# An attention and mixture kernel: scores of two groups moved up in the order of work, and one product moved ahead of a gate

## The chip, the cores and the metric

One core of a Trainium2 chip. The metric is the device time of one launch in microseconds (us). The kernel before takes 646.14 us (median of 3 runs, 645.95 to 647.18).

## What is computed

32 independent sequences of 128 tokens with 128 features go through four residual layers, all in float32:

```
x = x + lora(x)                    # rank 16, matrices chosen per sequence, + embedding
x = x + attention(x, side)         # 16 heads of 8; keys from x (masked by length) plus one self key from side
x = x + e*w0 + s0*w1 + s1*w2       # layer 2: expert by label, 2 shared; w = softmax(relu(first token outputs @ g1) @ g2)
x = x + eo*g0 + s0*g1 + s1*g2 + s2*g3   # layer 3: two experts mixed, 3 shared; gate as above, from 4 outputs
```

Every expert and shared part is `relu(x @ wi) @ wo` with 512 hidden features.

## The kernel before, in words

The 32 sequences are 8 groups of 4. For one group the two mixture layers are 32 *units* (four for each of 8 outputs): units 0 to 3 are the expert of layer 2, 4 to 11 its two shared parts, 12 to 19 the two experts of layer 3, 20 to 31 its three shared parts. A unit has a first product (`f1`: `x @ wi`, TensorE), a relu (ScalarE, and for shared units a low half by VectorE, since shared products run as three passes of high and low parts) and a second product (`f2`). Attention of the next group runs between the units.

The order is written out by hand. A table maps a place (a unit number, with quarters) to a list of steps. `among_units` writes all steps out: `f1` of unit u; steps at u - 0.25 and at u; `f2` of unit u - 1; steps at u + 0.5 (at units 11 and 12 `f2` 10 and 11 come before the steps at 11). A step is written with a letter for its group, relative to the walk: `p` the next one, `a` the walk's own, `f` the one before, `l` two before. `walk` calls, for every engine, the handler of that engine for each step that it has one for; so a step's place sets its place in each engine's stream, SP's queue of transfers too. There are nine walks: START is walk 0, SECOND walk 1, then FIRST_SCORES with STEADY for walk 2, SCORES with STEADY for walks 3 to 7, and LAST for walk 8. All are unrolled.

Steps that the change and the prediction touch, with the line of their instruction:

- `S b` (TensorE, L841): scores of sequence b (0 to 3) of the group, queries on partitions, 16 row-tiled products, only used for the row maxima. S 0 waits for the stacked keys and queries, which SP's step `stack` loads (the last three transfers at L598), later ones for the maxima of the one before (`dve_max`), since all four use the same four banks. `M k` (VectorE, L1467): maxima of half the heads, two M for each S.
- `mexp` (ScalarE, L1213) spreads the maxima, `mt` transposes them (TensorE, L869) and VectorE combines them with the self score (L1474); `mrow` (SP, L604) puts them as a row into the stacked queries. `self_sub` (GpSimd, L714) and `self_w` (ScalarE and GpSimd) make the self weight.
- `E b` (TensorE, L924): transposed scores with the maxima subtracted, after `mrow` (E 0) or after both exponentials of the E before it (E 2 after X 3); `X k` (ScalarE, L1177): exponentials, two for each E; `AV b` (TensorE, L942): weighted values. `fin`, `rec`, `att`, `wo`: the end of attention.
- `proj_v 1` (TensorE, L822): values of the keys, copied by ScalarE, then spread by GpSimd.
- `hid 0`, `logit 0` (TensorE, L1047, L1080), `soft 0`, `mix2`: the gate of layer 2. hid waits for ScalarE's copy of the output of unit 11 (L1255); VectorE makes a small product, logit sums it, VectorE and ScalarE do the softmax and VectorE mixes in 12 instructions (L1579). Unit 12's first product needs the first five of them. `hid 1` and so on are the gate of layer 3, `mix3` its mixing on GpSimd.
- Expert units: first product L992, second L1025. Shared units and projections: L750, L751, L755; low half on VectorE L1532.
- `load` (SP, L627): the input of the next group, 256 KB. `lora1` is its first reader. Refills of the ring of expert weights are part of `f1` on SP (L623). `high_w 4` and `split_w 4` split a shared weight once.

Of the kernel before, what the change touches and what calls it, by code (L numbers as in the profile page):

```python
# [71 lines left out]
def p(name, k=0):  # L72

    return 1, name, k

def a(name, k=0):

    return 0, name, k

def f(name, k=0):

    return -1, name, k

def l(name, k=0):

    return -2, name, k

def among_units(steps_at, started=0):

    steps = []
    for u in range(UNITS):
        if u >= started:
            steps.append(f("f1", u))
        steps += steps_at.get(u - 0.25, [])
        if u == L3_FIRST - 1:  # L100
            steps += [f("f2", u - 1), f("f2", u)]
        steps += steps_at.get(u, [])
        if u not in (0, L3_FIRST - 1, L3_FIRST):
            steps.append(f("f2", u - 1))
        steps += steps_at.get(u + 0.5, [])
    return steps + [f("f2", UNITS - 1)]

def join(*maps):

    return {u / 4: [s for m in maps for s in m.get(u / 4, [])] for u in range(4 * UNITS)}

def heads(step, name):
# [17 lines left out]
         p("lora1"), p("pad")]  # L132

SECOND = among_units(join(
    {0: [f("split2")], 1.5: [a("lora2"), a("split_s")], 2: [a("split_x")], 2.5: [a("proj"), a("proj_v", 0), p("load")],
     3: [a("k_high"), a("q_high"), a("k_low"), a("q_low"), a("save")], 3.5: [a("stack")], 4: [a("self")], 4.5: [f("high_w", 2)],
     5: [f("split_w", 2)], 6.5: [f("high_w", 3)], 7: [f("split_w", 3)], 8.5: [a("proj_v", 1)], 10: [a("S", 0), a("M", 0)], 10.5: [a("M", 1)],
     11: [f("hid", 0), f("logit", 0), a("S", 1), f("soft", 0), f("mix2"), a("M", 2)], 12: [a("M", 3)],
     12.5: [a("S", 2), a("M", 4)], 13: [a("M", 5)], 13.5: [f("high_w", 4)], 14: [a("S", 3), f("split3"), a("M", 6)], 14.5: [a("M", 7)],
     15: [a("mexp")], 15.75: [a("mt"), a("mrow")], 16: [a("self_sub")],  # L140
     16.75: [a("self_w")], 17: [a("E", 0), a("X", 0), f("split_w", 4)], 17.5: [a("X", 1)],
     18.5: [a("E", 1), a("X", 2)], 19: [a("AV", 0), a("X", 3)],
     20.5: [a("E", 2), a("X", 4)], 21: [a("AV", 1), a("X", 5)], 21.5: [a("fin", 0), a("E", 3), a("X", 6)],
     22: [a("rec", 0), a("rec", 1), a("X", 7)], 22.5: [a("AV", 2)], 23: [a("att", 0)], 23.5: [a("AV", 3), a("fin", 1)],
     24.5: [a("rec", 2), a("rec", 3)], 25: [a("att", 1), p("load_s"), p("lora1"), p("pad")], 26: [a("wo")],
     26.5: [p("lora2")], 27: [p("split_x"), p("split_s")],
     28: [p("proj"), p("proj_v", 0), p("k_high"), p("q_high"), p("k_low"), p("q_low")],
     28.5: [p("proj_v", 1), p("save")], 30: [p("self"), p("stack")]}), started=2)

FIRST_SCORES = {  # L150
    0: [f("split2")], 1.5: [l("hid", 1), a("S", 0), a("M", 0)], 2: [l("logit", 1), l("soft", 1), a("M", 1)],
    2.5: [a("S", 1), a("M", 2)], 3: [a("M", 3)], 3.5: [a("S", 2), a("M", 4), l("mix3", 0)],
    4: [a("M", 5)], 4.5: [l("mix3", 1)], 5: [a("S", 3), a("M", 6)], 5.5: [a("M", 7), l("mix3", 2)],
    6.5: [a("mexp"), l("mix3", 3)], 7: [a("mt"), a("mrow")], 7.5: [a("self_sub")]}

SCORES = {
    0: [f("split2"), a("M", 1)], 0.5: [a("S", 1), a("M", 2)], 1: [a("M", 3)], 1.5: [l("hid", 1), a("S", 2), a("M", 4)],
# [4 lines left out]
STEADY = {  # L162
     9: [a("E", 0), a("X", 0), a("X", 1)], 9.5: [a("self_w")],
     10.5: [a("E", 1), a("X", 2)], 10.75: [a("X", 3)],
     11: [f("hid", 0), a("E", 2), a("X", 4), f("logit", 0), f("soft", 0), a("X", 5), a("AV", 0), a("AV", 1), f("mix2"),
          a("E", 3), a("X", 6)],
     12: [p("load"), a("X", 7), a("fin", 0)], 13: [f("split3")], 14: [a("AV", 2)], 14.5: [a("rec", 0), a("rec", 1)],
     15.5: [a("AV", 3), a("att", 0)], 16.5: [a("fin", 1)], 17: [a("rec", 2)], 17.5: [a("rec", 3)],
# [1534 lines left out]
```

## Time and profile before

| | |
|---|---|
| median of 3 runs | 646.14 us |
| the profiled execution | 642.94 us |
| its span | 641.2 us |
| TensorE products busy | 607.1 us, 95% |
| VectorE busy | 385.8 us, 60% |
| ScalarE busy | 328.1 us, 51% |
| GpSimd busy | 139.7 us, 22% |
| mean granted TensorE clock | 0.975 |

Times in the profile are microseconds from the start of the span. In it walk 1 lasts from about 43 to 137.6, walk 2 starts at 137.6, and each later walk takes about 73 us. A busy TensorE is not one at its peak, as the ends of matmuls are modelled; the distance between starts is the better measure.

### The profile page before, as it was taken

To read this page: it belongs to the slowest core of one execution; us is meant where nothing else is said; L and a number is where in the kernel's file an instruction comes from. 1 tells how busy PE (TensorE), PEld (TensorE's weight loads), DVE (VectorE), ACT (ScalarE), POOL (GpSimd) and SP (SyncE) were. 2 spreads that over 40 slices of the span, in tenths; PEclk is the share of its full clock that TensorE was granted. 3 is DMA by queue.
4 is the path that set the end of the run, shared out by engine and by line. 5 is a ranking of instruction groups with operands and counts; after the bars stand their busy time and mean duration, and the time that the engine had idled before them with its cause. 6 is when DMAs were issued, how large, how long until landed. Compare 5 with 4: busy or idle time off the path is not lost.

```text
span 641.2 us, 13222 instructions
## 1 busy us (share of the span) xinstructions
PE 607.1 (95%) x4998; PEld 489.1 (76%) x4998; DVE 385.8 (60%) x790; ACT 328.1 (51%) x526; POOL 139.7 (22%) x201
## 2 busy tenths in 40 slices
PE   8969789998999999999999999999999999999996
PEld 6447577586787878878787887878797787988784
DVE  5986662947566655757475656657476665442426
ACT  3837337453636464464636466363745547353342
POOL 3411101026001070014301061013401160006000
PEclk8979979999899998999999999999999999999999
DMA  8055434053065132643155241643145240704200
GB/s 282 9 174 189 159 99 167 18 200 118 18 212 196 73 134 67 215 166 130 39 174 195 96 148 44 236 168 112 55 134 205 109 150 26 227 12 148 68 1 17
DMA packets 26284, 80.03 MB, mean 125 GB/s; under 512 B 4445, under 2 KB 4897, under 8 KB 24849
## 3 DMA queue, kind: packets, MB, share of 16 engines
q1 hardware_dynamic: 25356, 78.86, 35.4%
q8 instruction: 41, 0.67, 0.4%
q10 hardware_dynamic: 864, 0.32, 0.2%
q14 instruction: 23, 0.18, 0.1%
HBM read 69.47 MB, written 9.47 MB: 123 GB/s over the span
## 4 chain that ended last, share of the span: by engine, by line
PE 84%; DVE 11%; ACT 3%; issue 1%; DMA 1%; POOL 0%; DVEq 0%; POOLq 0%
PE banks L992 14%; PE banks L750 14%; PE banks L1025 13%; PE banks L755 13%; PE banks L751 12%; PE banks L942 4%; DVE m_nat L1467 3%; PE banks L924 2%; PE banks L841 2%; PE banks L1047 2%; PE banks L785 1%; DVE x L1579 1%; PE banks L822 1%; PE banks L791 1%; PE banks L955 1%
## 5 line engine op out<-in xcount | busy, mean ns | idle before, releaser
L1532 DVE SCALAR_TENSOR_TENSOR h_lo<-banks,h_hi 128x512 fp32r<-128x512 f32 x160 | 109.9, 689 | 130.5 <-ACT h_hi L1241 130.5
L1241 ACT ACTIVATE h_hi<-banks 128x512 fp32r<-128x512 f32 x160 | 95.4, 597 | 102.0 <-PE banks L755 97.6
L992 PE MATMUL banks<-x,ring 128*128 128x128 f32 x768 | 106.8, 286 | 5.2 <-DVE x L1579 3.6
L992 PEld LDWEIGHTS banks<-x,ring 128*128 128x128 f32 x768 | 96.2, 197 | 13.9 <-issue 5.7
L1025 PE MATMUL banks<-h_ex,ring 128*128 128x128 f32 x768 | 104.1, 279 | 0.0
L1025 PEld LDWEIGHTS banks<-h_ex,ring 128*128 128x128 f32 x768 | 95.2, 193 | 7.2 <-issue 2.9
L1467 DVE TENSOR_REDUCE m_nat<-banks 128x8 f32<-128x1024 f32 x64 | 76.5, 1218 | 17.9 <-PE banks L841 17.6
L1238 ACT ACTIVATE h_ex<-banks,wab_g 128x512 f32<-128x512 f32 x64 | 44.0, 687 | 79.8 <-PE banks L992 79.6
L1177 ACT ACTIVATE probs<-banks 128x1024 f32<-128x1024 f32 x64 | 64.3, 1023 | 22.3 <-PE banks L924 21.0
L750 PE MATMUL banks<-x_hi,sh_hi 128*128 128x512 f32 (+1 forms) x168 | 74.3, 442 | 0.0
L750 PE MATMUL banks<-h_hi,sh_hi 128*128 128x512 f32 x160 | 68.3, 427 | 0.1
L755 PE MATMUL banks<-h_lo,sh_hi 128*128 128x512 f32 x160 | 65.0, 406 | 2.5 <-DVE h_lo L1532 2.4
L755 PE MATMUL banks<-x_lo,sh_hi 128*128 128x512 f32 (+1 forms) x168 | 65.2, 388 | 0.0
L751 PE MATMUL banks<-x_hi,sh_lo 128*128 128x512 f32 (+1 forms) x168 | 65.0, 387 | 0.0
L751 PE MATMUL banks<-h_hi,sh_lo 128*128 128x512 f32 x160 | 63.1, 394 | 0.0
L725 POOL TENSOR_TENSOR kf<-s,k_self 128x256 f32<-128x256 f32 x16 | 11.6, 727 | 155.0 <-DVE k_self L1515 155.0
L1255 ACT ACTIVATE outs<-banks 128x512 f32<-128x512 f32 x54 | 32.3, 598 | 24.8 <-PE banks L755 13.6
L750 PEld LDWEIGHTS banks<-h_hi,sh_hi 128*128 128x128 f32 x160 | 30.1, 188 | 17.6 <-ACT h_hi L1241 7.1
L1241 ACT ACTIVATE h_ex<-banks 128x512 f32<-128x512 f32 x32 | 19.1, 597 | 46.6 <-PE banks L992 46.6
L755 PEld LDWEIGHTS banks<-h_lo,sh_hi 128*128 128x128 f32 x160 | 30.0, 188 | 16.5 <-DVE h_lo L1532 10.2
L750 PEld LDWEIGHTS banks<-x_hi,sh_hi 128*128 128x128 f32 x168 | 31.8, 189 | 8.6 <-issue 3.3
L942 PE MATMUL banks<-probs,vpad 128*32 128x128 f32 x1024 | 36.8, 294 | 0.8 <-ACT probs L1177 0.8
(192 smaller groups left out, 845.2 us busy)
## 6 DMA issues: line engine op xcount, KB each, us to landing
ring<-experts SPq DMA_DIRECT2D x96, 512.0 KB, 4.2
q_stack<-q_parts SPq DMA_DIRECT2D x21, 256.0 KB, 3.8
k_stack<-k_parts SPq DMA_DIRECT2D x7, 512.0 KB, 3.9
x<-xT SPq DMA_DIRECT2D x8, 256.0 KB, 2.8
s<-sT SPq DMA_DIRECT2D x8, 256.0 KB, 3.5
k_parts<-x_hi SPq DMA_DIRECT2D x7, 256.0 KB, 2.0
k_parts<-x_lo SPq DMA_DIRECT2D x7, 256.0 KB, 2.1
q_parts<-s_hi SPq DMA_DIRECT2D x7, 256.0 KB, 2.4
```

Source lines behind the costliest of these rows:

```text
L750: nc.tensor.matmul(out_ap, a_hi, b_hi, start=start, stop=False)
L751: nc.tensor.matmul(out_ap, a_lo, b_hi, start=False, stop=False)
L755: return nc.tensor.matmul(out_ap, a_hi, b_lo, start=False, stop=stop)
L942: last = nc.tensor.matmul(sums[rows, cols], vpad[:, b, g, jj], probs[:, b % 3, g, jj], start=(jj == 0), stop=(jj % 2 == 1), skip_group_che ...
L992: last = nc.tensor.matmul(bank[:, cc * P:cc * P + P], ring[:, n % RING, cc * P:cc * P + P], src, start=True, stop=True)
L1025: last = nc.tensor.matmul(bank[:, c * P:c * P + P], ring[:, n % RING, F + cc * P:F + cc * P + P], h_ex[:, u % 2, cc], start=(cc == 0 and o ...
L1177: nc.scalar.activation(probs[:, b % 3, two].rearrange("p g j t -> p g (j t)"), exp_banks(i, k), ACT.Exp).then_inc(act_exp, 1)
L1238: nc.scalar.activation(dst, bank_h[u % 2], ACT.Relu, scale=wab_g[:, o - SUMMED, c:c + 1]).then_inc(act_unit, 1)
L1241: nc.scalar.activation(dst, bank_h[u % 2], ACT.Relu).then_inc(act_unit, 1)
L1255: nc.scalar.activation(outs[:, TILE[o]].rearrange("p b t -> p (b t)"), out_bank(j, o), ACT.Copy).then_inc(act_out, 1)
L1467: nc.vector.tensor_reduce(m_nat[:, b, heads], scores(i, b)[:, 2 * half:2 * half + 2].rearrange("p g (j t) -> p (g j) t", j=J), AXX, ALU.ma ...
L1532: nc.vector.scalar_tensor_tensor(h_lo[:, u % 2], bank_h[u % 2], 0.0, h_hi[:, u % 2].bitcast(F32), ALU.max, ALU.subtract).then_inc(dve_lo, 1)
```

## The change

Three tables are edited and nothing else. In SECOND (walk 1) the scores start at 9 instead of 10 and nearly all that follows stands one unit earlier, to the end of the walk; S 1 comes before the gate instead of in it, `proj_v 1` goes from 8.5 into the gate's place, behind `soft 0`, and `load` of the next group goes from 2.5 to 18. In FIRST_SCORES (walk 2) S 0 goes to 0.75, with the rest moved up. In STEADY (walks 2 to 7) `E 2` goes in front of `hid 0`.

```diff
 SECOND = among_units(join(
-    ... 2.5: [a("proj"), a("proj_v", 0), p("load")],
+    ... 2.5: [a("proj"), a("proj_v", 0)],
-     5: [f("split_w", 2)], 6.5: [f("high_w", 3)], 7: [f("split_w", 3)], 8.5: [a("proj_v", 1)], 10: [a("S", 0), a("M", 0)], 10.5: [a("M", 1)],
-     11: [f("hid", 0), f("logit", 0), a("S", 1), f("soft", 0), f("mix2"), a("M", 2)], 12: [a("M", 3)],
-     12.5: [a("S", 2), a("M", 4)], 13: [a("M", 5)], 13.5: [f("high_w", 4)], 14: [a("S", 3), f("split3"), a("M", 6)], 14.5: [a("M", 7)],
-     15: [a("mexp")], 15.75: [a("mt"), a("mrow")], 16: [a("self_sub")],
-     16.75: [a("self_w")], 17: [a("E", 0), a("X", 0), f("split_w", 4)], 17.5: [a("X", 1)],
-     18.5: [a("E", 1), a("X", 2)], 19: [a("AV", 0), a("X", 3)],
+     5: [f("split_w", 2)], 6.5: [f("high_w", 3)], 7: [f("split_w", 3)], 9: [a("S", 0), a("M", 0)], 9.5: [a("M", 1)],
+     10.5: [a("S", 1), a("M", 2)],
+     11: [f("hid", 0), f("logit", 0), f("soft", 0), a("proj_v", 1), f("mix2"), a("M", 3)],
+     12: [a("S", 2), a("M", 4)], 12.5: [a("M", 5)], 13: [f("split3"), a("S", 3), a("M", 6)], 13.5: [a("M", 7)],
+     14: [a("mexp")], 14.5: [a("mt"), a("mrow")], 15: [a("self_sub"), f("high_w", 4)],
+     15.5: [a("self_w")], 16: [a("E", 0), a("X", 0)], 16.5: [a("X", 1)],
+     17.5: [a("E", 1), a("X", 2)], 18: [a("AV", 0), a("X", 3), f("split_w", 4), p("load")],
...
 FIRST_SCORES = {
-    0: [f("split2")], 1.5: [l("hid", 1), a("S", 0), a("M", 0)], 2: [l("logit", 1), l("soft", 1), a("M", 1)],
-    2.5: [a("S", 1), a("M", 2)], 3: [a("M", 3)], 3.5: [a("S", 2), a("M", 4), l("mix3", 0)],
-    4: [a("M", 5)], 4.5: [l("mix3", 1)], 5: [a("S", 3), a("M", 6)], 5.5: [a("M", 7), l("mix3", 2)],
-    6.5: [a("mexp"), l("mix3", 3)], 7: [a("mt"), a("mrow")], 7.5: [a("self_sub")]}
+    0: [f("split2")], 0.75: [a("S", 0), a("M", 0)], 1: [a("M", 1)], 1.5: [l("hid", 1), a("S", 1), a("M", 2)],
+    2: [l("logit", 1), l("soft", 1), a("M", 3)], 2.5: [a("S", 2), a("M", 4)], 3: [a("M", 5)],
+    3.5: [a("S", 3), a("M", 6), l("mix3", 0)], 4.5: [a("M", 7), l("mix3", 1)], 5.5: [a("mexp"), l("mix3", 2)],
+    6.5: [a("mt"), a("mrow"), l("mix3", 3)], 7.5: [a("self_sub")]}
 STEADY = {
-     11: [f("hid", 0), a("E", 2), a("X", 4), f("logit", 0), ...
+     11: [a("E", 2), f("hid", 0), a("X", 4), f("logit", 0), ...
```

All later places of SECOND (from 19.5 on) hold the same steps as before, each one unit earlier.

## Rows read from the trace of the kernel before

**Rows 1.** The page: the chain that ended last, by engine.

```profile
PE 84%; DVE 11%; ACT 3%; issue 1%; DMA 1%; POOL 0%; DVEq 0%; POOLq 0%
```

**Rows 2.** Timeline of TensorE, walk 1: start, length, line, operands, count, idle before.

```profile
66.43 1.05 PE L822 MATMUL banks<-wraw,x 128*128 128x128 f32 x8
...
73.85 0.49 PE L755 MATMUL banks<-h_lo,sh_hi 128*128 128x512 f32 x1 [0.67 <-DVE h_lo L1532]
75.12 0.80 PE L1047 MATMUL banks<-outs,g_sb 128*128 128x4 f32 x6 [0.78 <-ACT outs L1255]
76.19 0.39 PE L1080 MATMUL banks<-weighed,const 128*128 128x12 f32 x2 [0.26 <-DVE weighed L1542]
...
79.35 2.07 PE L992 MATMUL banks<-x,ring 128*128 128x128 f32 x8 [2.17 <-DVE x L1579]
83.45 1.12 PE L841 MATMUL banks<-k_stack,q_stack 32*128 32x128 f32 x16 [2.03 <-DVE m_nat L1467]
...
93.78 0.66 PE L869 MATMUL banks<-const,m_exp 128*128 128x128 f32 x4 [0.58 <-ACT m_exp L1213]
...
97.57 0.67 PE L924 MATMUL banks<-q_stack,k_stack 32*128 32x128 f32 x16 [1.34 <-DMA q_stack<-mt]
```

**Rows 3.** Timeline of VectorE, walk 1, at the gate.

```profile
77.89 3.24 DVE L1579 SCALAR_TENSOR_TENSOR x<-outs,gate,x 128x128 f32<-128x128 f32 x12
```

**Rows 4.** Transfers of the stacked queries: issue and time to landing, walks 1 and 2.

```profile
62.13 1.87 SPq L598 DMA_DIRECT2D q_stack<-q_parts  x3
...
DMA to landing us min/median/max: 4.0/4.3/4.7
...
135.80 1.73 SPq L598 DMA_DIRECT2D q_stack<-q_parts  x3
...
DMA to landing us min/median/max: 3.7/3.7/3.7
```

**Rows 5.** Stretches: length, TensorE busy (instructions), granted clock, DMA share, GB/s.

```profile
77.20:87.40 10.20, 6.03 (x37) 0.50 0.00 0
...
464.00:468.00 4.00, 4.00 (x64) 0.71 0.00 0
```

**Rows 6.** Timeline of TensorE, walk 2: S 1, S 3, mt and E 0.

```profile
145.77 0.67 PE L841 MATMUL banks<-k_stack,q_stack 32*128 32x128 f32 x16 [1.63 <-DVE m_nat L1467]
...
153.00 0.67 PE L841 MATMUL banks<-k_stack,q_stack 32*128 32x128 f32 x16 [0.95 <-DVE m_nat L1467]
...
156.79 0.66 PE L869 MATMUL banks<-const,m_exp 128*128 128x128 f32 x4 [0.15 <-ACT m_exp L1213]
...
160.97 0.67 PE L924 MATMUL banks<-q_stack,k_stack 32*128 32x128 f32 x16 [0.73 <-DMA q_stack<-mt]
```

**Rows 7.** Timeline of VectorE, walk 2: M 6 and M 7.

```profile
153.72 2.36 DVE L1467 TENSOR_REDUCE m_nat<-banks 128x8 f32<-128x1024 f32 x2 [0.18 <-PE banks L841]
```

**Rows 8.** Timeline of all engines at the gate of walk 4.

```profile
313.39 1.03 ACT L1177 ACTIVATE probs<-banks 128x1024 f32<-128x1024 f32 x1
...
314.28 0.49 PE L755 MATMUL banks<-h_lo,sh_hi 128*128 128x512 f32 x1
...
315.46 0.83 PE L1047 MATMUL banks<-outs,g_sb 128*128 128x4 f32 x6 [0.69 <-ACT outs L1255]
...
316.22 0.67 PE L924 MATMUL banks<-q_stack,k_stack 32*128 32x128 f32 x16
...
316.82 0.39 PE L1080 MATMUL banks<-weighed,const 128*128 128x12 f32 x2
...
317.14 1.95 PE L942 MATMUL banks<-probs,vpad 128*32 128x128 f32 x64
...
318.72 3.24 DVE L1579 SCALAR_TENSOR_TENSOR x<-outs,gate,x 128x128 f32<-128x128 f32 x12
...
320.17 2.05 PE L992 MATMUL banks<-x,ring 128*128 128x128 f32 x16 [0.47 <-DVE x L1579]
```

**Rows 9.** Timeline at the gate of walk 2: the AV products.

```profile
169.94 3.31 PE L942 MATMUL banks<-probs,vpad 128*32 128x128 f32 x64
```

More of the change, by code:

```diff
@@ L134 @@
 SECOND = among_units(join(
-    {0: [f("split2")], 1.5: [a("lora2"), a("split_s")], 2: [a("split_x")], 2.5: [a("proj"), a("proj_v", 0), p("load")],
+    {0: [f("split2")], 1.5: [a("lora2"), a("split_s")], 2: [a("split_x")], 2.5: [a("proj"), a("proj_v", 0)],
      3: [a("k_high"), a("q_high"), a("k_low"), a("q_low"), a("save")], 3.5: [a("stack")], 4: [a("self")], 4.5: [f("high_w", 2)],
-     5: [f("split_w", 2)], 6.5: [f("high_w", 3)], 7: [f("split_w", 3)], 8.5: [a("proj_v", 1)], 10: [a("S", 0), a("M", 0)], 10.5: [a("M", 1)],
-     11: [f("hid", 0), f("logit", 0), a("S", 1), f("soft", 0), f("mix2"), a("M", 2)], 12: [a("M", 3)],
-     12.5: [a("S", 2), a("M", 4)], 13: [a("M", 5)], 13.5: [f("high_w", 4)], 14: [a("S", 3), f("split3"), a("M", 6)], 14.5: [a("M", 7)],
-     15: [a("mexp")], 15.75: [a("mt"), a("mrow")], 16: [a("self_sub")],
-     16.75: [a("self_w")], 17: [a("E", 0), a("X", 0), f("split_w", 4)], 17.5: [a("X", 1)],
-     18.5: [a("E", 1), a("X", 2)], 19: [a("AV", 0), a("X", 3)],
[L143 to L148, printed above, removed]
@@ new lines @@
+     17.5: [a("E", 1), a("X", 2)], 18: [a("AV", 0), a("X", 3), f("split_w", 4), p("load")],
+     19.5: [a("E", 2), a("X", 4)], 20: [a("AV", 1), a("X", 5)], 20.5: [a("fin", 0), a("E", 3), a("X", 6)],
+     21: [a("rec", 0), a("rec", 1), a("X", 7)], 21.5: [a("AV", 2)], 22: [a("att", 0)], 22.5: [a("AV", 3), a("fin", 1)],
+     23.5: [a("rec", 2), a("rec", 3)], 24: [a("att", 1), p("load_s"), p("lora1"), p("pad")], 25: [a("wo")],
+     25.5: [p("lora2")], 26: [p("split_x"), p("split_s")],
+     27: [p("proj"), p("proj_v", 0), p("k_high"), p("q_high"), p("k_low"), p("q_low")],
@@ L150 @@
+     27.5: [p("proj_v", 1), p("save")], 29: [p("self"), p("stack")]}), started=2)
 FIRST_SCORES = {
-    0: [f("split2")], 1.5: [l("hid", 1), a("S", 0), a("M", 0)], 2: [l("logit", 1), l("soft", 1), a("M", 1)],
-    2.5: [a("S", 1), a("M", 2)], 3: [a("M", 3)], 3.5: [a("S", 2), a("M", 4), l("mix3", 0)],
-    4: [a("M", 5)], 4.5: [l("mix3", 1)], 5: [a("S", 3), a("M", 6)], 5.5: [a("M", 7), l("mix3", 2)],
-    6.5: [a("mexp"), l("mix3", 3)], 7: [a("mt"), a("mrow")], 7.5: [a("self_sub")]}
+    0: [f("split2")], 0.75: [a("S", 0), a("M", 0)], 1: [a("M", 1)], 1.5: [l("hid", 1), a("S", 1), a("M", 2)],
@@ L164 @@
      10.5: [a("E", 1), a("X", 2)], 10.75: [a("X", 3)],
-     11: [f("hid", 0), a("E", 2), a("X", 4), f("logit", 0), f("soft", 0), a("X", 5), a("AV", 0), a("AV", 1), f("mix2"),
+     11: [a("E", 2), f("hid", 0), a("X", 4), f("logit", 0), f("soft", 0), a("X", 5), a("AV", 0), a("AV", 1), f("mix2"),
           a("E", 3), a("X", 6)],
```

## The prediction

> **What bounds the kernel now.** I read the page first: TensorE carries 84% of the chain that ended last, VectorE 11% [rows 1]. So the time is TensorE's fixed stream of products plus the places where it idles or runs at its lower clock; an edit of the order can only act there. The waits by engine and the timeline then say where those are.
>
> Walk 1 (units of group 0 beside attention of group 1) has the largest. S 0 and S 1 stand on either side of unit 11 and the gate; unit 12 waits 2.17 us for mix2, S 2 waits 2.03 us for VectorE's maxima, the transposes wait 0.58 us, E 0 waits 1.34 us for the row of maxima that a transfer brings [rows 2]. VectorE shows why: mix2 takes 3.24 us from 77.89 on [rows 3], two M take 2.36 us [rows 7], and both M 2 and M 3 stand behind mix2. In walk 2 S 1 waits 1.63 us and S 3 0.95 us for maxima, and E 0 0.73 us [rows 6]. Walks 2 to 7 repeat one pattern at the gate: unit 11's last pass, 0.69 us idle until ScalarE has copied the tile, hid, E 2, logit, and unit 12 waits for mix2 [rows 8].
>
> **Parts, walk 1.** proj_v 1 (0.80 us on TensorE from its start to the next start) leaves the place ahead of unit 9 for the place behind logit, where TensorE waits for mix2 anyway. S 0 and S 1 move up, M 0 to M 2 with them.
>
> S 0 would be free to start at 66.43 + 0.69 = 67.12. Its stack comes by three transfers from 62.13 on, the last issued at about 63.4 and 4.7 us long [rows 4]: 68.1. So S 0 starts near 68.15, a new wait of 1.0 us, which undoes what leaving out proj_v 1 gave. An M starts 0.72 us after the start of its S (153.00 to 153.72 [rows 6, 7]) and the pair needs 2.36 us: done at 71.2, S 1 at 71.3. M 2 takes VectorE until 73.2, the low halves of units 10 and 11 stand between and behind; the last one is done at about 74.1, against unit 11's last pass at 73.85 now. This costs 0.3 us: hid, logit, soft and mix2 all come 0.3 late, mix2 at 78.2 to 81.4, unit 12 at 79.65.
>
> Behind mix2 one M is left instead of two, 1.2 us less, so S 2 starts at 82.6 instead of 83.45. TensorE runs at its lower level there, where an S takes 1.12 us instead of 0.67 [rows 2, 6], so M 4 starts 1.17 us behind it. M 4, M 5 last until 86.1, S 3 at 86.15, 2.6 us earlier than now. M 6 and M 7 wait for S 3 (at the low level) and for split3's low half on VectorE, done 87.8: they end at 90.1. In walk 2 mt stands 0.7 us behind the end of M 7, with the copy to m_exp between (156.08 to 156.79 [rows 6, 7]), so mt at 90.8, and at the present 3.79 us from mt to E 0 [rows 2], E 0 at 94.6. Now it is 97.57, but with units 17 (first product) and 15 (second product) done before it, which take some 0.9 us each (two first products take 2.05 us to the end of the last [rows 8]) and are now behind it: 97.57 - 1.8 = 95.77. **Gain 1.15 us**. What is late next is still the transfer behind mt, by some 0.6 us. The exponentials of self_w move one unit up too and ScalarE is held until GpSimd's 2.2 us subtraction is over; X 1 ends about 0.3 us before E 1 wants it. The later parts of the walk keep their distances to each other, and the wait at wo stays.
>
> SP's queue: load (one 256 KB transfer) goes from unit 2 to unit 18, some 14 us ahead of lora1, its reader. mrow goes ahead of the refills of units 15 and 16; the expert slot that it delays is wanted 8 us later. Both I cost at nothing; if that cover were gone, a refill late by the 2.4 us of mrow would show as a ring wait at unit 19.
>
> **Walk 2.** S 0 goes from behind hid to right behind unit 1. It needs the stack of its group. The last of three issues, at about 136.9, lands 3.7 us later [rows 4], 140.65; since projections move one unit (1.4 us) and the walk 1.15 us, it lands at 138.1, and TensorE gets there at 139.42 - 1.15 = 138.25: no wait, by 0.15 us. If it is late, some tenths are lost. Then M 0, M 1 end at 141.2, S 1 waits 0.65; logit stays behind it, M 3 behind the gate's chain (1.3 us) ends at 145.8: S 2 at 145.85 after 1.8 us of idling, S 3 at 149.0 after 0.6. Today S 1 is at 145.77 and S 3 at 153.00 [rows 6]. The waits do not vanish, but the chain of maxima is one S ahead: M 7 ends at 153.0 instead of 156.08 [rows 7], mt stands one product earlier, and the 0.73 us before E 0 goes. Counted through: second product of unit 4 at 151.9 (now 153.6), unit 7 behind mt, E 0 at 158.3 against 160.97. That is 2.7 us, of which 1.15 were brought along. **Gain 1.5 us**.
>
> **The gate, six walks (2 to 7).** In walk 4 unit 11's last pass starts at 314.28, X 3 is done at 314.42, hid, released by ScalarE's copy, starts at 315.46, E 2 at 316.22, logit at 316.82 [rows 8]. With E 2 first: it has what it needs when the pass leaves, starts at 314.6 and gives TensorE back at 315.2, before the copy is ready. hid keeps its 315.46. logit must now wait openly for VectorE's small product: in walk 1, where no E stands between, hid at 75.12 and logit at 76.19 are 1.07 us apart [rows 2], so logit at 316.53, 0.29 earlier. From logit to mix2 it takes 1.90 us in walk 4 and 1.70 us in walk 1 [rows 2, 3, 8], where no X stands in front of the gate's exponential; X 4 will be over by then, 0.20 us more. mix2 and unit 12 come 0.49 us earlier. Where the clock is low (below), TensorE and not mix2 sets unit 12 [rows 9] and only 0.29 is won. Three walks each: 3 x 0.49 + 3 x 0.29 = **2.3 us**, up to 2.9 if none is low.
>
> Sum: 1.15 + 1.5 + 2.3 = 5.0; with the upper gate price 5.6. I take 5.1. The profiled execution took 642.94 us for a span of 641.2, the median of the timed runs is 646.14; I take the difference as it is and subtract from the median: **641.0**.
>
 In walk 2 the AV products take 3.31 us for 64 at the low level, against 1.95 in walk 4, and unit 12 starts 6.9 us after the last pass instead of 5.9 [rows 8, 9]: 1.0 us each. The same instructions fall in one walk and not in another. The Trainium skill ("TensorE: Matmul & The Clock Gate", What's actually happening) says that the default state is throttled and activity releases it, and that the count of slow matmuls differs from run to run; by its first rule, an E in the idle place would keep the clock up, by its second it is a draw. The trace agrees with the second; on the first it says nothing yet.
>
> **Rivals.**
> 1. The gates' clock stays up. For it: 0.69 us of idling are filled ahead of hid. Against: 0.3 us open up ahead of logit, and hid itself is six products of 4 columns. It gives 3 x 1.0 + 0.6 more: 637.4. Chance 0.17.
> 2. Only the tail of the plan works: S 0 waits for its stack in both walks, and E 2 at the gate wins nothing, since unit 12 is set by TensorE. For it: margins of 0.15 us in walk 2 and a wait of 1.0 us in walk 1. It gives walk 1 0.7, walk 2 0.7, gate 6 x 0.2 = 2.6: 643.5. Chance 0.17.
> 3. It does nothing that can be told (0.2%, 1.3 us, is about what a measurement of this kernel can tell from no change): the new waits return everything. Against: the single M behind mix2 is certain. 646. Chance 0.07.
> 4. Slower, by the clock. In walk 2 the products between S 0 and S 3 have 3 us of idling among them, as walk 1 has where it fell for 10.2 us. If the clock falls there and stays low to the end of the chain of maxima, up to ten microseconds at half rate add about 5 us, and the remaining three gates falling too add 3: 649. It decides when the low level lasts beyond unit 6. Against: today's idling of the same size does not do it. Chance 0.05.
>
> **Numbers.** The forecast's own case has 0.54. Its own range, with the unknown landing of the stacks (0 to 0.5 us each), the gate's two prices and one low stretch more or less, is 639.3 to 642.7. The eight-in-ten range takes in most of rivals 1 and 2: 637.5 to 643.9. Faster by over 0.2%: 0.54 + 0.17 + 0.17 = 0.88; within 0.07; slower 0.05.
>
> **What would show it.** Right: S 0 of walk 1 waits about 1 us for q_stack; one M behind mix2 there and S 2 one microsecond earlier; E 0 of walk 2 about 2.7 us earlier and without its wait for the transfer; at each gate of walks 2 to 7 E 2 ahead of hid, no wait of hid over 0.3 us, a wait of about 0.3 us at logit, and 5.4 us from the last pass to unit 12 where the clock is high. Wrong: hid later than E 2's end allows, a ring wait at unit 19, a granted clock of 0.5 between the scores of walk 2, or low stretches at other gates than now, which would move the total by 1 us each.

## The result, and the profile after

The changed kernel takes **642.25 us** (median of 20 runs, 639.37 to 644.76) against 646.42 for the kernel before beside it (20 runs): ratio 0.9933, interval 0.9918 to 0.9947, so 4.2 us faster where 5.1 were forecast. The profiled execution took 641.42 us for a span of 639.4; that of before took 642.94, 3.5 under its kernel's median here, so the two profiles stand only 1.5 us apart and places are compared by their distances, not by the sum. The ratios and their intervals leave out executions that lie over 1.5% above the fastest of their kernel; medians and means hold them all. The page of the changed kernel: span, busy times, the granted clock in 40 slices, and the chain by engine.

```profile
span 639.4 us, 13222 instructions
...
PE 610.3 (95%) x4998; PEld 491.4 (77%) x4998; DVE 386.6 (60%) x790; ACT 329.0 (51%) x526; POOL 140.1 (22%) x201
...
PEclk9979969998899999999999999999999999999999
...
PE 85%; DVE 10%; ACT 2%; issue 1%; DMA 0%; POOL 0%; DVEq 0%; POOLq 0%
```

TensorE holds 85% of the chain, as before [rows 1]. The sixth digit of the clock is 6: that slice is walk 1, behind its gate.

**Walk 1.** The timeline of TensorE in the changed kernel, in the order of [rows 2]; the lines of the file are one higher than before. The three rows from 88.68 to 92.26 are the second product of unit 12, then the first of unit 14 and the second of unit 13.

```profile
68.89 0.67 PE L842 MATMUL banks<-k_stack,q_stack 32*128 32x128 f32 x16 [0.54 <-issue]
...
72.02 0.67 PE L842 MATMUL banks<-k_stack,q_stack 32*128 32x128 f32 x16 [0.18 <-DVE m_nat L1468]
...
75.00 0.50 PE L756 MATMUL banks<-h_lo,sh_hi 128*128 128x512 f32 x1
76.28 0.80 PE L1048 MATMUL banks<-outs,g_sb 128*128 128x4 f32 x6 [0.78 <-ACT outs L1256]
77.35 0.39 PE L1081 MATMUL banks<-weighed,const 128*128 128x12 f32 x2 [0.26 <-DVE weighed L1543]
77.59 1.14 PE L823 MATMUL banks<-wraw,x 128*128 128x128 f32 x8
80.65 2.08 PE L993 MATMUL banks<-x,ring 128*128 128x128 f32 x8 [1.92 <-DVE x L1580]
84.05 1.12 PE L842 MATMUL banks<-k_stack,q_stack 32*128 32x128 f32 x16 [1.32 <-DVE m_nat L1468]
85.10 2.08 PE L993 MATMUL banks<-x,ring 128*128 128x128 f32 x8
87.63 1.12 PE L842 MATMUL banks<-k_stack,q_stack 32*128 32x128 f32 x16 [0.46 <-DVE m_nat L1468]
88.68 2.07 PE L1026 MATMUL banks<-h_ex,ring 128*128 128x128 f32 x8
90.55 1.87 PE L993 MATMUL banks<-x,ring 128*128 128x128 f32 x8
92.26 1.06 PE L1026 MATMUL banks<-h_ex,ring 128*128 128x128 f32 x8
93.72 0.66 PE L870 MATMUL banks<-const,m_exp 128*128 128x128 f32 x4 [0.41 <-ACT m_exp L1214]
...
97.52 0.67 PE L925 MATMUL banks<-q_stack,k_stack 32*128 32x128 f32 x16 [0.47 <-DMA q_stack<-mt]
```

S 0 and S 1 are ahead of the gate, proj_v 1 is in the place behind logit, and the wait ahead of S 2 has shrunk from 2.03 to 1.32 us. And yet E 0 starts at 97.52 against 97.57 with two products more ahead of it before. The granted clock says most of why, by stretches (columns as in [rows 5], with all engines): the low level, which ended at 87.4 before, now lasts to about 92.5.

```profile
78.50:92.50 14.00, 10.30 (x70) 9.28 (x69) 10.70 (x21) 2.53 (x5) 3.68 (x12) 0.51 0.03 6
150.00:154.00 4.00, 4.00 (x32) 3.66 (x31) 2.20 (x3) 0.60 (x1) 3.84 (x5) 0.57 0.08 22
```

So the expert products between S 3 and `mt` take TensorE until 93.31, at half rate for the most part. The rest is in ScalarE's timeline at the end of that stretch. The copy that `mt` waits for stands behind the relu of unit 14, which itself waited 4.05 us for its slow product, though the maxima were there at 91.41; but this costs TensorE only the 0.41 us that it idles ahead of `mt`.

```profile
92.46 0.69 ACT L1239 ACTIVATE h_ex<-banks,wab_g 128x512 f32<-128x512 f32 x1 [4.05 <-PE banks L993]
93.04 0.62 ACT L1214 ACTIVATE m_exp<-m_nat 128x512 f32<-128x512 f32 x1
```

**The gate's mixing in walk 1** has grown as well. VectorE's and GpSimd's timelines there, one row of VectorE and the first of four like pairs of GpSimd (the steps that spread the values of proj_v 1):

```profile
79.05 3.81 DVE L1580 SCALAR_TENSOR_TENSOR x<-outs,gate,x 128x128 f32<-128x128 f32 x12
...
79.44 0.48 POOL L679 TENSOR_TENSOR vpad<-v_sb,mask_g 128x128 f32<-128x128 f32 x1 [27.96 <-ACT v_sb L1163]
79.87 0.56 POOL L681 COPY vpad<-mask_g 128x64 f32<-128x64 f32 x2
```

The same twelve instructions took 3.24 us before [rows 3]; the 0.57 us lie on the path to S 2, which waits for the M behind them.

**Walk 2.** TensorE's timeline, against [rows 6]:

```profile
139.33 1.95 PE L993 MATMUL banks<-x,ring 128*128 128x128 f32 x16
141.35 0.67 PE L842 MATMUL banks<-k_stack,q_stack 32*128 32x128 f32 x16
...
144.47 0.67 PE L842 MATMUL banks<-k_stack,q_stack 32*128 32x128 f32 x16 [0.58 <-DVE m_nat L1468]
...
148.98 0.67 PE L842 MATMUL banks<-k_stack,q_stack 32*128 32x128 f32 x16 [1.63 <-DVE m_nat L1468]
149.58 1.47 PE L993 MATMUL banks<-x,ring 128*128 128x128 f32 x8
150.84 1.92 PE L1026 MATMUL banks<-h_ex,ring 128*128 128x128 f32 x8
152.68 1.12 PE L842 MATMUL banks<-k_stack,q_stack 32*128 32x128 f32 x16
...
162.49 0.67 PE L925 MATMUL banks<-q_stack,k_stack 32*128 32x128 f32 x16
```

S 0 waits for nothing, the wait of E 0 for the transfer is gone, but the clock is low from 150 to 154 (0.57 in the mean of the stretch above) and an expert product of 1.1 us takes 1.9 there. From the walk's first expert product to E 0 it is 23.16 us, against 160.97 - 137.59 = 23.38 before.

**The gate.** TensorE's timeline in walk 5, where the clock stays high, and two rows of walk 4, where it does not:

```profile
316.75 2.96 PE L943 MATMUL banks<-probs,vpad 128*32 128x128 f32 x64
...
387.61 0.49 PE L756 MATMUL banks<-h_lo,sh_hi 128*128 128x512 f32 x1
388.03 0.67 PE L925 MATMUL banks<-q_stack,k_stack 32*128 32x128 f32 x16
388.79 0.83 PE L1048 MATMUL banks<-outs,g_sb 128*128 128x4 f32 x6
389.88 0.39 PE L1081 MATMUL banks<-weighed,const 128*128 128x12 f32 x2 [0.26 <-DVE weighed L1543]
390.20 1.95 PE L943 MATMUL banks<-probs,vpad 128*32 128x128 f32 x64
...
393.04 1.16 PE L993 MATMUL banks<-x,ring 128*128 128x128 f32 x8 [0.29 <-DVE x L1580]
```

E 2 fills the place ahead of hid, logit waits 0.26 us openly, and unit 12 starts 393.04 - 387.61 = 5.43 us behind the last pass, against 5.89 [rows 8]. The clock fell behind the gates of walks 2 and 4 here; before it fell in three.

So the 4.2 us do not come from where the forecast had half of them. From the first expert product of walk 1 to E 0 the changed kernel needs 53.16 us, against 97.57 - 1.8 - 43.61 = 52.16 before (the 1.8 us are the two products now behind it, the forecast's estimate): 1.0 us lost where 1.15 were to be won. From unit 12 of walk 2 to unit 12 of walk 7 it needs 537.49 - 175.06 = 362.4 us, against 365.5.

### The profile page after: what moved, and what is told of

It reads as the page before. It is cut to its first block, busy times and chain, and to the rows that moved or that the text cites. A ratio compares the mean times of both kernels' runs of the same rounds, so it can differ in the third digit from the quotient of the medians.

```text
span 639.4 us, 13222 instructions
## 1 busy us (share of the span) xinstructions
PE 610.3 (95%) x4998; PEld 491.4 (77%) x4998; DVE 386.6 (60%) x790; ACT 329.0 (51%) x526; POOL 140.1 (22%) x201
## 4 chain that ended last, share of the span: by engine, by line
PE 85%; DVE 10%; ACT 2%; issue 1%; DMA 0%; POOL 0%; DVEq 0%; POOLq 0%
PE banks L993 14%; PE banks L751 14%; PE banks L1026 14%; PE banks L756 13%; PE banks L752 12%; PE banks L943 4%; PE banks L842 3%; DVE m_nat L1468 3%; PE banks L1048 2%; PE banks L925 2%; DVE x L1580 1%; PE banks L786 1%; PE banks L792 1%; PE banks L823 1%; PE banks L956 1%
## 5 line engine op out<-in xcount | busy, mean ns | idle before, releaser
L1026 PE MATMUL banks<-h_ex,ring 128*128 128x128 f32 x768 | 105.5, 281 | 0.0
L1242 ACT ACTIVATE h_ex<-banks 128x512 f32<-128x512 f32 x32 | 19.1, 597 | 48.8 <-PE banks L993 48.8
L752 PEld LDWEIGHTS banks<-x_hi,sh_lo 128*128 128x128 f32 x168 | 31.8, 189 | 7.2 <-issue 2.9
```

The source lines that it names most:

```text
L752: nc.tensor.matmul(out_ap, a_lo, b_hi, start=False, stop=False)
L1026: last = nc.tensor.matmul(bank[:, c * P:c * P + P], ring[:, n % RING, F + cc * P:F + cc * P + P], h_ex[:, u % 2, cc], start=(cc == 0 and o ...
L1242: nc.scalar.activation(dst, bank_h[u % 2], ACT.Relu).then_inc(act_unit, 1)
```

## The experiments

Two theories stood at the start. Theory A, the forecast's: the time is won by the order, by the terms 1.15, 1.5 and 2.3 us. Theory B, the clock's (rival 1 carried further): it is won at the gates, where the clock stays up more often, and the new orders of walks 1 and 2 give back what they win. A number helps in all that follows: each timed run gives its span and mean granted clock, so the time at the low level is (1 - clock) x 2 x span. Over the 56 runs of the kernel before that stand beside the experiments it is 39.7 us in the mean (28 to 61), and a line through them gives 0.33 us of span for 1 us at the low level (0.31 without the two longest of them). "At 30" below is a kernel's mean span moved along this line to 30 us at the low level: what the order is worth with the clock taken out, as far as a straight line can do it.

| kernel | median us (runs) | ratio, interval | low level, mean us | at 30 |
|---|---|---|---|---|
| before | 646 to 647 (56) | | 39.7 | 641.6 |
| changed | 642.25 (20) | 0.9933 [0.9918, 0.9947] | 36.8 | 637.4 |
| w1_only | 649.31 (12) | 1.0034 [0.9998, 1.007] | 46.1 | 641.3 |
| w2_only | 648.79 (12) | 1.0004 [0.9971, 1.0037] | 44.1 | 641.9 |
| gate_only | 641.63 (10) | 0.9911 [0.9876, 0.9946] | 30.2 | 639.1 |
| w1_w2 | 646.34 (12) | 0.9988 [0.9954, 1.0021] | 44.3 | 639.7 |
| gate_dummy | 642.66 (7) | 0.993 [0.9902, 0.9957] | 28.6 | 641.5 |
| proj_early | 640.97 (6) | 0.9904 [0.9869, 0.9939] | 33.9 | 637.6 |
| after_fill1 | 637.61 (6) | 0.9875 [0.9833, 0.9918] | 22.8 | |
| gate_fill1 | 639.16 (6) | 0.9881 [0.9844, 0.9919] | 20.6 | |
| af_fill12 | 637.27 (5) | 0.9868 [0.9825, 0.9911] | 19.1 | |
| af_fill012 | 635.84 (6) | 0.9853 [0.9813, 0.9893] | 11.4 | |
| af_fillall | 637.29 (5) | 0.9856 [0.9814, 0.9898] | 11.7 | |
| old_fillall | 637.23 (6) | 0.9869 [0.9829, 0.991] | 10.2 | |

### One table at a time

Of the three edited tables, `w1_only` takes over SECOND alone, `w2_only` FIRST_SCORES alone, `gate_only` STEADY alone, and `w1_w2` all but STEADY. The last line of the diff is the whole of `gate_only`:

```diff
 STEADY = {
-     11: [f("hid", 0), a("E", 2), a("X", 4), f("logit", 0), ...
+     11: [a("E", 2), f("hid", 0), a("X", 4), f("logit", 0), ...
```

> The kernel before with the change of walk 1 alone. Theory A (the sums of the prediction hold, order by order): 1.15 us faster than before. Theory B (the clock takes walk 1's gain: with S 0 and S 1 ahead of the gate the stretch behind it is sparser for longer, the low level lasts one stretch of 3.4 us more than before, as the profile of the changed kernel showed, and ScalarE's copy for mt stands behind unit 14's late product): between 0.5 us faster and 1 us slower, low from about 78 to 92 in the profile. Both: no change of the distances in walks 3 to 7 except where single gates fall to the low level or not.

> The kernel before with the change of walk 2 alone; its stacked keys and queries come as late as before (projections not moved), so S 0 stands ready 1.2 us ahead of them. Theory A: S 0 waits about 1.2 us for q_stack, S 3 comes at 151 to 152 instead of 153.0, 0.3 to 0.8 us faster than before. Theory B (the sparser stretch between S 0 and S 3 falls to the low clock, as in the changed kernel at 150 to 153.9): a low stretch of about 3.4 us between S 1 and S 3 in the profile, and no gain or up to 1 us slower.

> The kernel before with E 2 ahead of hid alone (walks 2 to 7). Theory A: 0.49 us less from unit 11's last pass to unit 12 where the clock is high (5.40 instead of 5.89), 0.29 where it is low: 2.3 us faster, up to 2.9. Theory B (E 2 in the idle place keeps the clock up at the gates as well): no more than one of six gates low, 3.5 to 5 us faster.

> The changed kernel without the change of the gate (E 2 again behind hid). Theory A: 2.65 us faster than before. Theory B: walks 1 and 2 give together 0 to 1 us, since each has a longer or a new low stretch. Difference to the changed kernel (4.3 us faster than before): by A about 2 us, by B 3.5 or more.

Measured: the gate alone wins 5.7 us by its ratio, over Theory B's 3.5 to 5, though two of its six gates fell in the profile where Theory B allowed one; its interval and that of the whole change overlap, so which of the two is faster is not settled. Walks 1 and 2 together win nothing that can be told (0.9988, interval over 1). `w1_only` comes out 0.34% slower, 2.2 us, more than the 1 us that Theory B allowed, with an interval that just touches 1; `w2_only` is level. Both tables of the first walks raise the time at the low level, from 40 to 44 to 46 us; the profile of `w1_only` has the same stretch at 0.51 from 78.5 to 92.5 as the changed kernel, and that of `w1_w2` is at 0.53 from 144 to 155, some ten microseconds in walk 2 where the profile of the kernel before has none. With the clock taken out, the first two tables together are worth 1.9 us, and nothing when one stands alone. One reason is in the trace of `w2_only` (TensorE, walk 2; its profiled execution took 655.64 us, and only the releaser is read): S 0, moved up alone, meets a stack that is not there.

```profile
143.57 0.67 PE L841 MATMUL banks<-k_stack,q_stack 32*128 32x128 f32 x16 [1.67 <-DMA q_stack<-q_parts]
```

Theory A's sizes for walks 1 and 2 do not show in the times; that the gate wins more than its order says is Theory B's. It remains to show that this is the clock.

### The gate's clock without its order

`gate_dummy` keeps the order of before and puts two more products of 128 columns ahead of hid 0, into a bank that nobody reads before it is overwritten. Each float32 product stands as two in the counts of the trace. The output is the same.

```diff
 STEADY = {
-     11: [f("hid", 0), a("E", 2), ...
+     11: [a("fill", 2), f("hid", 0), a("E", 2), ...
...
+            def fill(i, n):
+
+                for _ in range(n):
+                    nc.tensor.matmul(bank_h[1][:, 0:P], x1[:, 0], wraw[:, 2], start=True, stop=True)
```

> The kernel before with its own order, and in the idle place ahead of hid 0 of walks 2 to 7 two extra products of 128 columns (two operands at hand, into a bank that nobody reads): no order changes, only TensorE is busier there. Theory A (the gate's gain is the 0.29 to 0.49 us a walk by which logit and the exponential come sooner): 0 to 0.2% slower. Theory C (a good part of the gate's gain is that fewer gates fall to the low clock once the place ahead of hid is filled): 2 to 3.5 us faster than before, mean granted clock 0.970 or more over the runs against 0.967, and a narrower spread of the runs.

Measured: 0.993, so 4.5 us won, more than the 2 to 3.5 expected, for six times half a microsecond of work that nobody uses. The time at the low level fell from 39.7 to 28.6 us and the mean span from 644.8 to 641.0, 0.34 us for each; at an equal low time (641.5 against 641.6) nothing is left. TensorE's timeline at its gate of walk 4 shows the order's distance unchanged, 319.41 - 313.50 = 5.91 us for 5.89 [rows 8]:

```profile
313.50 0.50 PE L755 MATMUL banks<-h_lo,sh_hi 128*128 128x512 f32 x1
313.84 0.60 PE L832 MATMUL banks<-wraw,x 128*128 128x128 f32 x4
...
319.41 2.05 PE L997 MATMUL banks<-x,ring 128*128 128x128 f32 x16 [0.47 <-DVE x L1584]
```

One of the six gates fell in this profile, three in that of the kernel before. So rival 1's mechanism is real, and it can be had without moving anything. `gate_only`, at nearly the same low time, is another 1.9 us shorter in its mean span (639.1): that is the order, against 2.3 forecast.

### The place of proj_v 1

`proj_early` is the changed kernel with `a("proj_v", 1)` back at 8.5, out of the list of place 11.

> The changed kernel with proj_v 1 back at 8.5, all else as changed. In its place behind logit GpSimd's spreading of the values ran beside mix2, which took 3.81 us instead of 3.24. Theory D (that costs): mix2 3.24 again, unit 12 comes 0.2 to 0.6 us sooner after logit, S 0 no later than now because it waits for its stack anyway: 0.3 to 0.6 us faster than the changed kernel. Theory A (the place of proj_v 1 is indifferent): within 0.2 us. By the clock theory it could also be slower, as TensorE has one thing less to do between logit and unit 12.

Measured: 0.9904, with an interval that overlaps the changed kernel's, so Theory D's 0.3 to 0.6 us can't be told from nothing by the times. VectorE's and GpSimd's timelines of this run show the mixing back at its old length, and GpSimd's steps ten microseconds ahead of it:

```profile
80.01 3.24 DVE L1580 SCALAR_TENSOR_TENSOR x<-outs,gate,x 128x128 f32<-128x128 f32 x12
...
69.24 0.40 POOL L679 TENSOR_TENSOR vpad<-v_sb,mask_g 128x128 f32<-128x128 f32 x1 [17.77 <-ACT v_sb L1163]
69.58 0.41 POOL L681 COPY vpad<-mask_g 128x64 f32<-128x64 f32 x2
```

What this wins, hid's place 0.7 us later takes back: from the first expert product to E 0 it is 53.07 us, against 53.16. In the traces the place of this product makes no difference to the sum that could be told.

### Walk 1 with its clock held up

`after_fill1` is the changed kernel with 17 such extra products in walk 1, where TensorE waits anyway; `gate_fill1` is `gate_only` with 21 of them in the old order of walk 1.

```diff
 SECOND (changed order)
-     11: [f("hid", 0), f("logit", 0), f("soft", 0), a("proj_v", 1), f("mix2"), a("M", 3)],
-     12: [a("S", 2), a("M", 4)], ...
+     11: [a("fill", 3), f("hid", 0), a("fill", 1), f("logit", 0), f("soft", 0), a("proj_v", 1), a("fill", 8), f("mix2"), a("M", 3)],
+     12: [a("fill", 5), a("S", 2), a("M", 4)], ...
```

> The changed kernel with 17 extra products of 128 columns in the idle places of walk 1 (3 ahead of hid, 1 ahead of logit, 8 behind proj_v 1, 5 ahead of S 2), into a bank that nobody reads. Theory B (the low level cost walk 1 its gain): the clock stays high in walk 1, E 0 of walk 1 comes at 95.6 instead of 97.5, 1.9 us faster than the changed kernel, 6 us faster than before. Theory E (the chain of maxima on VectorE bounds walk 1 whatever the clock): within 0.5 us of the changed kernel. If the clock falls all the same, the extra products run at half rate and it is up to 1.5 us slower.

> The change of the gate alone, with 21 such extra products in the idle places of walk 1 in its old order (3 ahead of hid, 1 ahead of logit, 9 behind S 1, 8 behind unit 12). Theory B: the clock stays high in walk 1 and 1.5 to 2 us are won against the gate's change alone, 7 us against before. Theory E: within 0.5 us of the gate's change alone. This against after_fill1 says what the order of walk 1 and 2 is worth when the clock of walk 1 is out of the way: by A 1.15 to 2.6 us for the changed order.

Measured: `after_fill1` 0.9875, some 3.7 us under the changed kernel's 0.9933, and `gate_fill1` 0.9881, 1.9 us under `gate_only`; both as Theory B had it or better. Between the two lie 0.4 us, far inside their intervals. TensorE's timeline of `after_fill1` and the same stretch of 14 us as above, now at 1.00:

```profile
78.26 1.95 PE L833 MATMUL banks<-wraw,x 128*128 128x128 f32 x16
80.35 1.16 PE L998 MATMUL banks<-x,ring 128*128 128x128 f32 x8
...
83.75 0.67 PE L847 MATMUL banks<-k_stack,q_stack 32*128 32x128 f32 x16 [1.13 <-DVE m_nat L1473]
...
90.83 0.66 PE L875 MATMUL banks<-const,m_exp 128*128 128x128 f32 x4 [0.41 <-ACT m_exp L1219]
...
94.63 0.67 PE L930 MATMUL banks<-q_stack,k_stack 32*128 32x128 f32 x16 [0.47 <-DMA q_stack<-mt]
```

```profile
78.50:92.50 14.00, 10.95 (x113) 10.05 (x112) 11.18 (x21) 3.74 (x7) 3.90 (x13) 1.00 0.12 37
```

From the first expert product (44.00) to E 0 it is 50.63 us, 2.5 less than without the extra products. But the old order with its clock up gets there in 50.3 us. TensorE's timeline of `gate_fill1` has hid and E 0:

```profile
77.28 0.80 PE L1052 MATMUL banks<-outs,g_sb 128*128 128x4 f32 x6
...
97.90 0.67 PE L929 MATMUL banks<-q_stack,k_stack 32*128 32x128 f32 x16 [1.35 <-DMA q_stack<-mt]
```

From hid to E 0 that is 20.62, less the 1.8 us as above 18.82; with 31.51 from the start to hid, as in the kernel before [rows 2] (this run's own start of the walk was slower), it makes 50.33. At the high level the new order of walk 1 is worth nothing up to E 0, and the filled kernels below say the same of the whole walk.

### Filling more, and taking the orders back

`af_fill12` adds 9 extra products to `after_fill1` in walk 2 (2 ahead of S 1, 7 ahead of S 2), `af_fill012` 14 more at the end of START, behind `AV 3`, `af_fillall` one behind hid 0 and one behind E 3 in walks 2 to 7. `old_fillall` has the old SECOND and FIRST_SCORES, the new gate, and filling in all these places.

```diff
 STEADY (af_fill012 to af_fillall)
-     11: [a("E", 2), f("hid", 0), a("X", 4), f("logit", 0), ... a("E", 3), a("X", 6)],
+     11: [a("E", 2), f("hid", 0), a("fill", 1), a("X", 4), f("logit", 0), ... a("E", 3), a("fill", 1), a("X", 6)],
```

> The changed kernel with the extra products in walk 1 and 9 more in walk 2 (2 ahead of S 1, 7 ahead of S 2). The clock fell at 150 in walk 2 of the changed kernel and did not with walk 1 alone filled, so this is a matter of where the stretch falls. Theory B: low time over the runs falls by one stretch in some of them, 0 to 1 us faster than with walk 1 alone filled. Theory E: the same or 0.2 us slower.

> As the one before, with 14 extra products of 128 columns at the end of the start as well, where TensorE waits 3.3 us for GpSimd ahead of first_wo and the clock is low from 40 to 47. Theory B: the first two units of group 0 run at the high level (two first products 1.95 us instead of 3.4 to 3.7), low time 6.8 us less, 1.5 to 2.5 us faster than without them. Theory E: the start is bound by the transfers and the chain of group 0, within 0.3 us.

> As the one before, with 2 extra products at each gate of walks 2 to 7 (1 ahead of logit, 1 behind E 3, each in a wait of 0.26 to 0.29 us). Theory B: no gate falls, 1 to 2 us faster than the one before, 633 to 635 us, granted clock 0.99. If the 0.2 us products do not fit their waits: up to 0.6 us slower.

> The orders of walks 1 and 2 as in the kernel before, E 2 ahead of hid as changed, and extra products in all idle places (start, walk 1, walk 2, gates), so that the clock is held as far as it goes and the orders alone are left. Theory A (the sums of the prediction): 2.65 us slower than the changed orders so filled. Theory F (the new order of walk 1 is worth nothing once the clock is high, since E 0 is 50.6 us behind the first units there and 50.3 by the old order; walk 2's is worth 1.3 us): 0.7 to 1.5 us slower.

`af_fill12` is level with `after_fill1` (0.9868 and 0.9875), as both theories allowed. `af_fill012` has the lowest time of all, 635.84 us at 0.9853: some 9.5 us under the kernel before and 5 under the changed one, and 1.0 under `af_fill12` by the ratios, where 1.5 to 2.5 were expected. Its timeline of TensorE shows the first expert products of walk 1 at full speed (2.05 us for sixteen rows that take 3.71 in the changed kernel), and walk 2 as the forecast had it (its 22.0 us stand below):

```profile
43.42 2.05 PE L1003 MATMUL banks<-x,ring 128*128 128x128 f32 x16 [1.18 <-DVE x L1531]
...
134.80 1.95 PE L1003 MATMUL banks<-x,ring 128*128 128x128 f32 x16
136.68 0.67 PE L852 MATMUL banks<-k_stack,q_stack 32*128 32x128 f32 x16
...
156.79 0.67 PE L935 MATMUL banks<-q_stack,k_stack 32*128 32x128 f32 x16
```

Walk 2's first product to E 0: 156.79 - 134.80 = 21.99 us. In `old_fillall`, same clock and old order, it is 23.59. In `af_fillall`, where S 0 waits 1.08 us, it is 23.15; the transfers of its stack, the last issued at 134.5, took up to 5.0 us to land there, against 4.0 in the changed kernel. The whole of walk 1, from its first expert product (43.42, 44.84 and 43.68) to that of walk 2 (134.80, 136.51 and 135.16), takes 91.38 us in `af_fill012` and 91.67 in `af_fillall`, with the new order, and 91.48 in `old_fillall`, with the old one.

`af_fillall` has a clock of 0.994 in its profile and is no faster than `af_fill012` (0.9856 and 0.9853). Its profile says what became of the extra products at the gates. From unit 11's last pass to unit 12 five of the six take 5.44 us and one, at the low level, 7.00; in `af_fill012` four take 5.44 and two, at the low level, 6.69 and 6.68. So one fall fewer is won, a fall costs 0.3 us more, as the extra products run at half rate too, and 0.9 us in all are left. In this execution they were lost in front: it was 1.4 us later at the first expert product of walk 1, where the two kernels are alike, and S 0 had its wait in walk 2. `old_fillall` ends level with `af_fillall`, 637.23 and 637.29, where I had expected 2.65 us or 0.7 to 1.5 between them: by the distances above walk 1 gives 0.2 us to the old order and walk 2, with that wait, 0.4 to the new one. With intervals of 0.4% either way, differences of under 2 us among the filled kernels are not settled.

## Why the forecast held, and which of its steps did not

The total was held by two misses of opposite sign: walks 1 and 2 gave less than half of their terms, the gate more than twice its own. That they nearly cancel is luck.

**Walk 1, 1.15 us: this step failed.** Distances from the walk's first expert product (43.61, 44.36 and 44.00 in the three traces):

| | forecast | changed | after_fill1, clock up |
|---|---|---|---|
| S 0 | 24.54 | 24.53 | |
| hid | 31.81 | 31.92 | 31.97 |
| unit 12 | 36.04 | 36.29 | 36.35 |
| S 2 | 38.99 | 39.69 | 39.75 |
| S 3 | 42.54 | 43.27 | 42.88 |
| mt | 47.19 | 49.36 | 46.83 |
| E 0 | 50.99 | 53.16 | 50.63 |

Up to unit 12 the chain came as worked out, the new wait of S 0 and the 0.3 us at the gate among it. (TensorE idled 0.54 us ahead of S 0, not 1.0, as it came there later.) Then two terms are missing. The first is 0.6 to 0.7 us at S 2: the mixing takes 3.81 us instead of 3.24 beside GpSimd's steps, which the forecast had put there without a price ("mix2 at 78.2 to 81.4"). The second is 1.4 us between S 3 and mt: 93.72 - 87.63 = 6.09 us, against 90.8 - 86.15 = 4.65. The forecast hung mt on the maxima, "mt stands 0.7 us behind the end of M 7", taken from walk 2, where the clock was high, and let the low level end with S 3. Here the low level went on. S 3 and the three products behind it hold TensorE for 5.68 us by themselves, and the copy adds 0.41; in `after_fill1` they take 3.54 and the copy the same 0.41. So it is TensorE's own slow products that make mt late, in a stretch that the new order had made longer. With the clock up the end of the column is met again, though S 2 stays 0.7 us late; but the old order gets there too (50.3), so at the high level the step wins nothing: 1.15 us were forecast, 1.0 us was lost as it ran, and -0.3 us is left with the clock up. That the clock stayed low longer because S 0 and S 1 left the sparse place fits all traces with this order (changed, `w1_only`, `w1_w2`, `proj_early`), and filling the place removes it; that it was these two steps, and not the others moved, no run told apart.

**Walk 2, 1.5 us: the mechanism was right, the gain mostly not kept.** At full clock E 0 stands 21.99 us behind the first product, the forecast said 158.3 - 136.44 = 21.9, and the old order needs 23.59: the order is worth 1.6 us. In the profile of the changed kernel 0.2 us of it is left, as the low stretch from 150 to 154 lies between S 2 and S 3. This is rival 4's mechanism in a small size: 3.4 us long, and paid for by the gain. In `w1_w2` it has the ten microseconds that the rival named (0.53 from 144 to 155); that kernel was level with the one before all the same. The margin of 0.15 us for the stack was as thin as said: S 0 finds it in the changed kernel, and waits for it in `af_fillall` (1.08 us) and in `w2_only`, which lacks the earlier projections.

**The gate, 2.3 us: the order's price was right, the clock's part was left to rival 1.** The order is right to a few hundredths (5.43 us for 5.4, no wait at hid, 0.26 for 0.3 at logit) and worth 1.9 to 2.5 us by `gate_only`. But `gate_only` measured 5.7 us (and on top of walks 1 and 2, 0.9933 against 0.9988, it is 3.6): some 10 us less at the low level are the rest, 3.1 us at 0.33 for each, and `gate_dummy` shows that filling the 0.69 us alone brings 4.5. Rival 1, which I gave 0.17, was half true: the low stretches at the gates get fewer, they do not vanish. The Trainium skill ("TensorE: Matmul & The Clock Gate", What's actually happening) names both sides that I weighed: activity releases the throttle, and the number of slow matmuls differs from run to run. The trace of before bore out only the second; the runs bear out both. The fill shifts the low time and does not end its scatter: 23 to 33 us over the 7 runs of `gate_dummy`, 28 to 61 over the 56 of before.

**What cost nothing** did cost nothing: SP's queue, the load moved to 18 and `mrow` ahead of the refills show no wait of TensorE for the ring.

The sum in the end, by the table: the gate 5.7 us, walks 1 and 2 together 0.8, and the whole 4.3 in place of 6.5. That the parts do not add up may be the clock, whose losses need not be those of one part; their intervals of 0.3% each would allow it too. With the clock taken out the forecast stands better. The traces at the high level give -0.3 us for walk 1, 1.6 for walk 2 and six times 0.46 for the gate, 4.1 in all, and the column "at 30" gives 641.6 - 637.4 = 4.2, against the 5.0 that were added up; what is short is walk 1. On top came 3 us less at the low level, about 1 us by the line.

## What to carry to other kernels

Before moving work out of a sparse place on TensorE, look at the granted clock behind that place, and work out the sum at both levels: the new order of walk 1 lost 1.0 us as it ran and was worth nothing at the high level, and both new orders had longer or new low stretches in their profiles. Where such a place can't be closed by moving work, a few products that nobody reads can close it for less than they cost: 40 of them took another 5 us off this kernel. And when a step comes late, count first what its own engine does ahead of it: the copy that mt waited for stood behind a slow relu, but only 0.41 us of the wait was the copy's, and the rest were TensorE's own slow products.

## What the runs showed of the hardware

**The price of the low level.** Across runs of one kernel 1 us at 1.2 GHz costs 0.33 us, and by `gate_dummy` 0.34; a fall behind a gate of the changed kernel costs 1.1 us (6.54 from 314.15 to 320.69 in walk 4, 5.43 in walk 5). Where whole walks were filled, it was less: from the changed kernel to `af_fill012` 25 us fewer at the low level brought 5 us, 0.2 for each, the cost of the extra products included. The Trainium skill ("TensorE: Matmul & The Clock Gate", Terms) puts the penalty at this time times one less the ratio of the clocks, which makes half of it, an estimate by that formula. The runs stay below. One reason fits the traces: TensorE also waits for others in those stretches (it was busy for 10.30 of the 14.00 us from 78.5 to 92.5), and a wait does not get longer with its clock.

**VectorE beside GpSimd.** The twelve mixing instructions took 3.24 us alone and 3.81 beside GpSimd's steps, in the profiles of the changed kernel, `w1_only` and `w1_w2`; GpSimd's took 0.46 to 0.56 us instead of 0.40 and 0.41. Moved ten microseconds apart (`proj_early`), both are back. The Trainium skill ("SBUF — State Buffer", SBUF: two separate sides) says that a VectorE instruction with two inputs in SBUF and a GpSimd instruction that reads it lock each other out for a whole instruction. The mixing has two such inputs, and the direction agrees; the size is far below, since 3.24 us of the one and some 3.2 us of the other were both done within 4.1 us, which two that take turns can't do, as far as the profile's spans of GpSimd can be trusted.

**Open.** Why the same gate falls in one walk and not in another was not found, nor which of the steps that moved makes the low stretch of walk 1 longer.
